# One transformer layer on one core: projections in two sweeps over 64-row halves, and transposing fills moved ahead of a step's second pair of score tiles

### Which function is being tuned?

```python
h = _layernorm(x) * (1 + ca) + sa
Q, K, V = proj(Wq, bq), proj(Wk, bk), proj(Wv, bv)          # 16 heads of 16
probs = softmax(Q @ K.T / sqrt(16)) * col_scale             # col_scale: 0.5 for key 0, else 1
x = x + ga * ((probs @ V) @ Wo.T + bo)
h = _layernorm(x) * (1 + cb) + sb
def step(c, xt):                                            # scanned over the batch axis of h
    ft = sigmoid(xt @ wf.T + c @ uf.T + bf)
    it = sigmoid(xt @ wi.T + c @ ui.T + bi)
    gt = tanh(xt @ wc.T + c @ uc.T + bc)
    return ft * c + it * gt
x = x + gb * tanh(h @ wo.T + c_final @ uo.T + bo)
```

### What does the change do?

A projection in a phase's steps (not in the prologue, not in the tail, not a late one) is no longer a series of 128-row matmuls into one bank. Each product is cut into 64-row halves: in the first sweep, rows 0 to 63 make the first 256 columns of the tile in one bank and rows 64 to 127 the second 256 columns in the next bank; in the second sweep the halves are swapped, and the sums are completed. The second sweep waits on a semaphore for the first. The last two maxima scores of the step stand between the sweeps. A fill of the shared ring now takes two turns of the ring (two banks). A transposing fill stands directly behind the values, in front of the second pair of exponent tiles; ScalarE and VectorE evacuate it at the matching place.

```diff
 FEATURES = ("oT", "hT", "h2T")
+PROJECTIONS = ("qk", "v", "wo", "gate", "pre")
 BY_ACT = ("maxT", "oT", "hT", "h2T", "qk", "gate", "mod_rows")
...
         if self.by_turns:
             return []
-        at = {i: (name, k) for i, name, k in self.plan}
         ring = []
         for i in range(STEPS):
-            ring += [4 * i + n for n in range(4)]
-            if i in at and at[i] not in self.late:
-                ring.append(at[i])
+            tiles = [4 * i + n for n in range(4)]
+            pair = [self.at[i], self.at[i]] if self.shares_ring(i) else []
+            if self.behind_values(i) and not self.in_a_row(i):
+                ring += tiles[:2] + pair + tiles[2:]
+            else:
+                ring += tiles + pair
         assert all(isinstance(user, int) for user in ring[-TURNS:])
         return ring
+    def shares_ring(self, i):
+
+        return i in self.at and self.at[i] not in self.late
+
+    def by_halves(self, name, k):
+
+        return not self.by_turns and name in PROJECTIONS and (name, k) not in self.late
+
+    def behind_values(self, i):
+
+        return self.shares_ring(i) and not self.by_halves(*self.at[i])
+
     def in_a_row(self, i):
-        return i - 1 not in self.at or self.at[i - 1] in self.late
+        return not self.shares_ring(i - 1)
     def turn(self, user):
         n = self.ring.index(user)
+        return (n - len(self.ring)) % TURNS, self.ring[n - TURNS] if n >= TURNS else None
+
+    def second_turn(self, user):
+
+        n = self.ring.index(user) + 1
         return (n - len(self.ring)) % TURNS, self.ring[n - TURNS] if n >= TURNS else None
     def full(self, name, k):
...
         halves = nc.dram_tensor("halves", (BATCH, 2, PIECES, D, L), F32, kind="Internal").ap()
-        scoresT = [pb(f"scoresT{i}", [P, HALF]) for i in range(TURNS)]
+        scoresT_pair = [pb(f"scoresT{i}", [P, 2, HALF]) for i in range(TURNS // 2)]
+        scoresT = [scoresT_pair[i // 2][:, i % 2, :] for i in range(TURNS)]
         scores = [pb(f"scores{i}", [P, HALF]) for i in range(BANKS)]
         acc = pb("acc", [P, HALF])
...
         block = ctx.enter_context(nc.Block())
         before, first, mid, last, after = phases()
+        halved = [(ph.b, name, k) for ph in (first, *map(mid, range(1, BATCH - 1)), last)
+                  for _, name, k in ph.plan if ph.by_halves(name, k)]
+        sweeps = {projection: n + 1 for n, projection in enumerate(halved)}
         def q_of(slot, h):
             return stack[TILE * h:TILE * (h + 1), slot, 0, :]
...
                 return turns[ph.places[sum(ph.order[name, k])]]
             if (name, k) in ph.late:
                 return scores[ph.late.index((name, k)) % BANKS]
+            if ph.by_halves(name, k):
+                return scoresT_pair[ph.turn((name, k))[0] // 2][:, :, 0:D]
             return scoresT[ph.turn((name, k))[0]]
+
+        def two_halves(ap):
+
+            return ap if len(ap.shape) == 3 else by_token(ap)
         def qk_before(ph, name):
...
             def take_turn(ph, user):
                 place, prior = ph.turn(user)
+                if not isinstance(user, int):
+                    place, prior = ph.second_turn(user)
                 if prior is None:
                     wait_past(pe, exp_done, 4 * STEPS * ph.b - TURNS + place + 1)
                 elif isinstance(prior, int):
                     wait_past(pe, exp_done, 4 * STEPS * ph.b + prior + 1)
                 else:
                     wait_read(ph, *prior)
-                return scoresT[place]
+                return scoresT[ph.turn(user)[0]]
             def exponents(ph, i, n):
...
                         one = mm(by_token(dst)[:, c, :], f_lo[:, dt, t], w_hi[:, u, dt, :], start=False,
                                  stop=(dt == DT - 1))
                 return one
+
+            def project_by_halves(dst, moving, swap):
+
+
+                for n, (weights, features) in enumerate(moving):
+                    for t in range(2):
+                        g = slice(TILE * (t ^ swap), TILE * (t ^ swap) + TILE)
+                        one = mm(dst[:, t, :], weights(t)[g], features(t)[g], start=(swap, n) == (0, 0),
+                                 stop=(swap, n) == (1, len(moving) - 1))
+                return one
+
+            def feature_products(et, operands):
+                rows_of = slice(et * P, (et + 1) * P)
+                for hi, lo, u in operands:
+                    for dt in range(DT):
+                        for w, f in ((w_hi, hi), (w_hi, lo), (w_lo, hi)):
+                            yield (lambda t, w=w, u=u, dt=dt: w[:, u, dt, rows_of],
+                                   lambda t, f=f, dt=dt: f[:, dt, t * D:(t + 1) * D])
+
+            def token_products(u, k):
+                for dt in range(DT):
+                    for f, w in ((f_hi, w_hi), (f_hi, w_lo), (f_lo, w_hi)):
+                        yield (lambda t, f=f, dt=dt: f[:, dt, (2 * k + t) * P:(2 * k + t + 1) * P],
+                               lambda t, w=w, dt=dt: w[:, u, dt, :])
+
+            def project(ph, name, k, swap):
+
+                dst = bank(ph, name, k)
+                if swap == 0:
+                    take_turn(ph, (name, k))
+                if name == "qk":
+                    th = k % 2
+                    if swap == 0:
+                        pe.wait_ge(split_features, ph.split("hT", 2 * th + 1))
+                    half = slice(th * HALF, (th + 1) * HALF)
+                    products = feature_products(k // 4, [(f_hi[:, :, half], f_lo[:, :, half], WQ + k // 2 % 2)])
+                elif name == "gate":
+                    th, et, gate = k // 6, k // 3 % 2, k % 3
+                    half = slice(th * HALF, (th + 1) * HALF)
+                    operands = [(f_hi[:, :, half], f_lo[:, :, half], WF + gate)]
+                    if swap == 0:
+                        pe.wait_ge(split_features, ph.split("h2T", 2 * th + 1))
+                    if ph.b > 1:
+                        operands.append((cell_hi, cell_lo, UF + gate))
+                        if swap == 0:
+                            pe.wait_ge(cell_split, 2 * (ph.b - 2) + th + 1)
+                    products = feature_products(et, operands)
+                else:
+                    source, u = {"v": ("hT", WV), "wo": ("oT", WO), "pre": ("h2T", WX)}[name]
+                    if swap == 0:
+                        pe.wait_ge(split_features, ph.split(source, 2 * (k // 2) + 1))
+                    products = token_products(u, k)
+                if swap == 1:
+                    pe.wait_ge(first_sweep, sweeps[ph.b, name, k])
+                project_by_halves(dst, list(products), swap).then_inc(full if swap else first_sweep, 1)
             def transpose_tokens(dst, src, k):
                 th, dt = divmod(k, 2)
...
                 for i in range(STEPS):
+                    has_values = prior or i >= LAG
                     for n in range(4 if ph.in_a_row(i) else 2):
                         exponents(ph, i, n)
                     if maxima_run(ph, i):
                         for n in (0, 1):
                             max_scores(ph, i, n)
-                    if prior or i >= LAG:
+                    if has_values:
                         weigh_values(ph, i)
+                    if ph.behind_values(i):
+                        fill(ph, *ph.at[i])
                     if not ph.in_a_row(i):
                         for n in (2, 3):
                             exponents(ph, i, n)
+                    halves = ph.shares_ring(i) and ph.by_halves(*ph.at[i])
+                    if halves:
+                        project(ph, *ph.at[i], swap=0)
                     if maxima_run(ph, i):
                         for n in (2, 3):
                             max_scores(ph, i, n)
-                    if i in ph.at:
+                    if halves:
+                        project(ph, *ph.at[i], swap=1)
+                    elif i in ph.at and not ph.behind_values(i):
                         fill(ph, *ph.at[i])
             pe.wait_ge(consts, 1)
...
                         act.wait_ge(split_done, 8 * (ph.b + 1) + n - 1)
                     else:
                         act.wait_ge(split_features, ph.split("hT", n + 2))
-                    run(whole[:, n % 2, :], src, ACT.Identity,
+                    run(by_token(whole[:, n % 2, :]), two_halves(src), ACT.Identity,
                         bias=cols[:, BQ + which, et:et + 1],
                         scale=1.0 if which else SCALE).then_inc(act_read, 1)
                 elif name == "mod_rows":
...
                     exponentials(ph, i, range(first_tiles))
                     if i % KT == LAG - 1 and (prior or i >= KT):
                         evacuate_output(ph, i // KT)
+                    if ph.behind_values(i):
+                        evacuate(ph, *ph.at[i])
                     exponentials(ph, i, range(first_tiles, 4))
-                    if i in ph.at:
```

(21 more changed lines are left out.)

### What did one profiled run look like?

The page is one execution under the profiler, slowest core; times in us unless marked ns, Lnnn a source line. Parts: engine busy times, 40 slices in busy tenths (PEclk is TensorE's granted clock), DMA queues, the critical chain, the costliest instruction groups (busy, mean ns, idle before and its releaser), DMA issues.

```text
span 1050.6 us, 16566 instructions
## 1 busy us (share of the span) xinstructions
PE 998.5 (95%) x5840; PEld 502.1 (48%) x5840; DVE 826.7 (79%) x1524; ACT 653.7 (62%) x1231; POOL 296.6 (28%) x414
## 2 busy tenths in 40 slices
PE   5899999999999999999999999999999999999893
PEld 4654444433344444454354454555444345554782
DVE  6488977899899888887998887676788996631578
ACT  3106777677777767767767767555676776566142
POOL 4123443345153433000543413020441112102600
PEclk9967999999999999999998999999999999999997
DMA  6933124122512331121512421021312110001504
GB/s 248 181 100 76 40 79 124 37 76 46 121 33 71 92 117 31 44 77 36 117 32 72 136 87 54 9 74 36 78 32 72 32 32 2 12 32 63 228 1 160
DMA packets 58146, 78.56 MB, mean 75 GB/s; under 512 B 20816, under 2 KB 39120, under 8 KB 57040
## 3 DMA queue, kind: packets, MB, share of 16 engines
q1 hardware_dynamic: 57872, 77.11, 25.7%
q10 hardware_dynamic: 192, 0.39, 0.3%
HBM read 44.97 MB, written 27.26 MB: 69 GB/s over the span
## 4 chain that ended last, share of the span: by engine, by line
PE 84%; DVE 11%; DMA 2%; issue 1%; ACT 1%; ACTq 0%; SPq 0%; DVEq 0%
PE acc L488 23%; PE scoresT L469 18%; PE scores L446 15%; DVE max_half L824 7%; PE scoresT L503 5%; PE scoresT L505 4%; PE scoresT L504 4%; PE scoresT L513 2%; PE scoresT L522 2%; PE scoresT L515 2%; PE scoresT L514 2%; PE scoresT L549 2%; PE scores L503 1%; PE scores L505 1%; PE scores L504 1%
## 5 line engine op out<-in xcount | busy, mean ns | idle before, releaser
L824 DVE TENSOR_REDUCE max_half<-scores 128x1 f32<-128x512 f32 x1024 | 645.1, 682 | 135.5 <-PE scores L446 134.6
L705 ACT ACTIVATE probs<-scoresT 128x512 f32<-128x512 f32 x1024 | 546.5, 600 | 192.6 <-PE scoresT L469 191.2
L446 PE MATMUL scores<-stack 48*128 48x512 f32 x1024 | 282.0, 439 | 15.4 <-DVE max_half L824 11.5
L488 PE MATMUL acc<-probs,v_now 128*32 128x512 f32 x2048 | 274.9, 609 | 0.0
L469 PE MATMUL scoresT<-stack 51*128 51x512 f32 x1024 | 261.0, 480 | 2.0 <-ACT probs L705 1.4
L469 PEld LDWEIGHTS scoresT<-stack 51*128 51x128 f32 x1024 | 106.5, 186 | 219.4 <-ACT probs L705 182.0
L446 PEld LDWEIGHTS scores<-stack 48*128 48x128 f32 x1024 | 138.7, 190 | 118.2 <-DVE max_half L824 106.4
L488 PEld LDWEIGHTS acc<-probs,v_now 128*32 128x32 f32 x2048 | 40.7, 108 | 78.7 <-issue 48.0
L1287 POOL TENSOR_SCALAR max_parts<-neg_max 128x16 bf16<-128x16 f32 x31 | 6.3, 203 | 241.5 <-DVE neg_max L833 223.8
L503 PE MATMUL scoresT<-f_hi,w_hi 128*128 128x512 f32 x134 | 59.6, 445 | 4.7 <-DVE f_lo L892 4.7
L1173 POOL TENSOR_SCALAR f_hi<-whole 128x512 fp32r<-128x512 f32 x36 | 22.8, 633 | 138.9 <-ACT whole L738 116.9
(11 more groups left out here) (220 smaller groups left out, 968.5 us busy)
## 6 DMA issues: line engine op xcount, KB each, us to landing
stack<-halves SPq DMA_DIRECT2D x378, 64.0 KB, 2.9
halves<-parts SPq DMA_DIRECT2D x32, 512.0 KB, 2.8
x<-in_x SPq DMA_DIRECT2D x4, 1024.0 KB, 8.0
xn<-in_x SPq DMA_DIRECT2D x3, 1024.0 KB, 6.0
x_spill<-x SPq DMA_DIRECT2D x3, 1024.0 KB, 4.3
pre_spill<-attn SPq DMA_DIRECT2D x12, 256.0 KB, 2.0
stack<-pre_spill SPq DMA_DIRECT2D x3, 1024.0 KB, 6.9
probs<-x_spill SPq DMA_DIRECT2D x12, 256.0 KB, 9.6
```

What stands on the lines that cost most here:

```text
L446: mm(scores[m % BANKS][:, :], q_of(slot, h)[0:STACK, kt * P:(kt + 1) * P], k_of(slot, h)[0:STACK, kh * HALF:(kh + 1) * HALF], start=True, ...
L488: one = mm(acc[j:j + 32, :], v_now[:, kt, head * VW:head * VW + 32], probs[:, step % (LAG + 1), h, qh * HALF:(qh + 1) * HALF], start=(kt = ...
L705: run(probs[:, step % (LAG + 1), h, qh * HALF:(qh + 1) * HALF], scoresT[ph.turn(m)[0]], ACT.Exp).then_inc(exp_done, 1)
L824: v.tensor_reduce(max_half[:, hp % 2, col:col + 1], scores[m % BANKS][:, :], AX.X, ALU.max).then_inc(scores_used, 1)
```

### How fast was the old version?

| what | before |
|---|---|
| time, median of 3 | 1053.41 us (1052.48 to 1061.6) |
| the profiled execution's own time, and its span | 1052.47 us, 1050.6 us |
| TensorE matmul (PE) busy | 998.5 us, 95% |
| VectorE (DVE) busy | 826.7 us, 79% |
| ScalarE (ACT) busy | 653.7 us, 62% |
| GpSimd (POOL) busy | 296.6 us, 28% |
| mean granted TensorE clock | 0.975 of full speed |
| chain of work that ended last, by engine | PE 84%, DVE 11%, DMA 2% |
| the same chain, by line | values L488 23%, exponent tiles L469 18%, maxima scores L446 15%, the maxima L824 7%, projections L503 to L505 13% |

### What was expected?

The prediction took TensorE to bound the steps where the change acts. From 1053 us it took 31 for projections, added 6 handed back by VectorE and 3 for transposing fills: 1031 us, range 1014 to 1056.

### Faster or slower?

New time over old: 1.0231, so slower.

The changed kernel took 1076.53 us (median of 4, 1074.09 to 1089.25) against 1055.88 us for the kernel before: a ratio of 1.0231, 95% interval 1.0183 to 1.0279. It is slower, though the interval leaves open whether by more than 2%. The profiled execution's span is 1072.3 us at a mean granted clock of 0.978, against 1050.6 us at 0.975.

What follows compares the result with a forecast made beforehand.

Steps and rivals of the forecast that it cites:

- TensorE's queue as the bound: Steps where the change acts: TensorE, 95% busy with 84% of the chain, bounds them, so time taken off it mostly counts.
- together about zero, +3: About 98 transposing fills: 0.1 to 0.2 us of tiling changes saved each, against a new evacuation wait; net +3 us.
- a wait of 0.3 us for the evacuation: 67 slowly evacuated transposing fills: ScalarE needs 0.78 us, only 0.67 us of tiles stand between; about 0.3 us new wait.
- The two banks of a transposing fill: Transposing fills' two banks are the next step's first two tiles' turns; priced within the new wait of about 0.3 us.
- 31 us less 6 handed back: Projection steps: about 0.35 us gained in each of 89, 31 us; VectorE, near its limit in some, hands back perhaps 6.
- the forecast's rival: Long rows of pairs: half loads run one behind the other, 0.22 us a pair, about 1150 us; chance of slower 0.14.
- The change of tiling: Around projections: switching between 64-row and 128-row work costs about 0.21 us before and after; avoiding it saves about 0.4 us.

### Why was the prediction wrong?

The forecast was 1031 us, faster by about 22; measured were 1076.53 us, slower by 2.3%. The main cause is the new place of the transposing fills. Moved behind the values, with one bank each and the projections as before, they made the kernel 3.5% slower (1094.0 us beside 1056.84 us), more than the sweeps give back (about 1.2%). Their second bank is a second cause in the same steps: alone, it cost 1.9%.

- **TensorE's queue as the bound: the assumption behind the failure.** Time on TensorE was taken to count, mostly, because TensorE is 95% busy and VectorE 79%. These are averages. In the step of one transposing fill of the kernel before, VectorE was busy for 3.11 of 3.14 us (2.62 of 2.95 us in the next), so what matters there is when VectorE gets its next tile. Before, the values and the fill lay one behind each pair of maxima scores, so that VectorE had time for two maxima of about 0.64 us after each pair. With the move the values and the fill lie together, then four score tiles follow with only two exponent tiles between the pairs. In the changed kernel's step VectorE ran dry for 1.04 us, and then the fourth score waited 0.47 us for one of three banks.

- **The transposing fills, "together about zero, +3": the term that failed.** Changes of tiling saved were set against a wait of 0.3 us for the evacuation of 67 fills by ScalarE. Measured were +47.8 us over 96 steps. A step with a feature transpose (oT, hT, h2T) went from 3.11 to 3.58 us, 16.7 us over 36 steps. A step with a norm (the transpose of the attention output, to divide it by its sums) went from 2.86 to 3.64 us, 23.4 us over 30 steps, nearly half of the loss, and the forecast gave these steps no wait at all: their fill is evacuated by VectorE itself, for 0.75 us in front of the maxima that it is late with. The 67 fills that ScalarE evacuates include 31 of maxT (the maxima transposed), which take it 0.25 us each; their steps lost 7.7 us. The evacuation wait exists in the feature steps, but it is not the one that ends last: with ScalarE's evacuation of the features cut to 64 of 512 columns the kernel took 1077.06 us, no less. With maxima over half of the columns the transposing steps' excess over the old order fell from 47.8 to 29.3 us, and the gap of the two kernels from about 21 to 10.75 us; then the evacuation showed as the next wait. So VectorE's late tiles make part of the loss; how the rest divides between ScalarE's evacuation and VectorE's own evacuation of the norm fills was not separated.

- **The two banks of a transposing fill: seen, mispriced.** Such a fill now holds two of the four banks that exponent tiles and fills share. The prediction priced the second bank as part of that wait. With the second bank alone, fills at the step's end and projections as before, the kernel took 1077.44 us, ratio 1.0191: the next step's second exponent tile then waits for one exponential more. With the sweeps and two banks, but no move, it was 1061.43 us, ratio 1.0063. So even without the move this change would not have paid: the second bank took back what the sweeps gave. The two causes do not add up: the move with one bank lengthened the transposing steps by 41.3 us, the second bank alone by 30.4 us, both together (without sweeps) by 41.1 us. Whether the sweeps would pay with one bank for each transposing fill at the step's end was not run.

- **The sweeps, 31 us less 6 handed back: about right in their own steps, too high for the whole.** Projection steps fell from 4.305 to 4.007 us, 26.5 us over 89 steps, close to the 25 forecast, but partly by luck: 4.6 to 6.0 us of such a fall also appear in the three runs without sweeps whose transposing steps are longer. With the sweeps the transposing steps were 4.5 to 6.7 us longer than in the same arrangement without them. Put in with all else kept, the sweeps took about 1.2% off the time, some 12 to 13 us. A pair of half products starts every 0.12 us, as forecast, and the forecast's rival, the two half loads one behind the other at 0.22 us a pair, did not happen. The gain of a step is 0.30 us, not 0.35: between the sweeps the pair of scores takes 0.34 us and not 0.23, as the second sweep's loads do not start under it.

- **The change of tiling.** In the kernel before, the first of a projection's products took 0.34 us to the next start and the last 0.33 us, against 0.23 us for those between: the changes to and from 128 rows cost about 0.2 us. The Trainium skill's page "TensorEngine Tiling (Array Packing)", section "Tiling Modes", says that a change of tiling mode drains TensorE, and that tiles can load and multiply in parallel. The extra time fits the first, though no row shows a drain as such; the two half loads of a pair, together done in 0.19 us, agree with the second.

### What carries over to other kernels?

When an engine's queue is reordered, draw when every other engine receives its tiles and how many banks lie between: VectorE, 79% busy on average but 3.11 of 3.14 us in a transposing step, lost time at unchanged work once it got its tiles in bursts. Read the busy share in the steps that a change touches, not over the span. A projection or transpose in TensorE's queue is also a spacer between tiles for others, and a second bank claimed for one user is taken from the neighbours' slack, so both have to be priced for the steps that gain nothing from the change. Sort step lengths by what the step contains before and after: gain and loss in different steps then show at once, where the total shows only their difference.

### What did the runs show of the hardware?

Pairs of 64x256 float32r products on the two row halves kept a pace of 0.12 us over a whole sweep, with a new pair of 64x128 loads for each pair (0.19 us for both loads), so the loads of both halves stay hidden. Cutting the maxima to half of the columns made one take 417 ns instead of 682, not half; the kernel before gained 4.3% from that alone (ratio 0.9574), more than any change of order here.
